# A GRU solved by sweeps: 92 items instead of 96, with the exact base one sweep earlier

**Trace summary.** The page is one execution under the profiler, slowest core; times in us unless marked ns, Lnnn a source line. Parts: engine busy times, 40 slices in busy tenths (PEclk is TensorE's granted clock), DMA queues, the critical chain, the costliest instruction groups (busy, mean ns, idle before and its releaser), DMA issues.

```text
span 241.6 us, 5247 instructions; the slowest of 8 cores (240.7 to 241.7 us)
## 1 busy us (share of the span) xinstructions
PE 232.2 (96%) x1744; PEld 187.1 (77%) x1744; DVE 187.8 (78%) x413; ACT 171.8 (71%) x503; POOL 118.1 (49%) x172
## 2 busy tenths in 40 slices
PE   8999999999999999999999999979999999999992
PEld 3223788888888888888888888867888888888781
DVE  3145972457768999999999979868888888888885
ACT  2016234657868887777778588988888888888982
POOL 2000002222224444444444349997777777777971
PEclk9999999999999999999999999999999999999997
DMA  6999940000000000000000000000000000000013
GB/s 139 287 319 328 339 163 0 0 3 1 0 0 3 0 3 3 4 0 0 3 0 4 0 4 0 0 3 1 3 1 0 4 0 4 0 3 0 0 49 130
DMA packets 3087, 10.87 MB, mean 45 GB/s; under 512 B 738, under 2 KB 738, under 8 KB 2804
## 3 DMA queue, kind: packets, MB, share of 16 engines
q1 hardware_dynamic: 2592, 10.49, 13.5%
q10 hardware_dynamic: 468, 0.05, 0.2%
HBM read 9.49 MB, written 1.05 MB: 44 GB/s over the span
## 4 chain that ended last, share of the span: by engine, by line
PE 63%; DVE 13%; ACT 5%; issue 4%; POOL 3%; ACTq 0%; POOLq 0%; DVEq 0%
PE p_rn L826 25%; PE p_z L826 12%; PE p_rn L796 12%; PE p_z L796 6%; PE p_rn L815 3%; PE p_rn L817 3%; DVE p_rn L608 2%; DVE p_rn L617 2%; DVE h L639 2%; PE p_rn L808 2%; PE p_z L808 2%; ACT y L398 1%; DVE wih_sb L593 1%; POOL d L323 1%; DVE xb L662 1%
## 5 line engine op out<-in xcount | busy, mean ns | idle before, releaser
L313 POOL TENSOR_TENSOR add<-wo_sb,x_sb 128x256 f32<-128x256 f32 x96 | 69.8, 728 | 69.8 <-ACT x_sb L433 50.2
L826 PE MATMUL p_rn<-d,whh 128*128 128x256 f16 x320 | 56.0, 273 | 2.9 <-POOL d L323 2.8
L826 PE MATMUL p_rn<-h,whh 128*128 128x256 f16 x320 | 54.8, 273 | 0.0
L433 ACT ACTIVATE x_sb<-p_rn 128x256 f32<-128x256 f32 x96 | 36.7, 383 | 12.3 <-DVE p_rn L605 4.4
L826 PE MATMUL p_z<-d,whh 128*128 128x256 f16 x160 | 43.6, 272 | 0.0
L826 PE MATMUL p_z<-h,whh 128*128 128x256 f16 x160 | 43.6, 272 | 0.0
L402 ACT ACTIVATE wk_sb<-p_rn 128x256 f32<-128x256 f32 x80 | 30.8, 385 | 14.7 <-PE p_rn L826 14.3
L617 DVE TENSOR_TENSOR p_rn<-p_rn,gi 128x256 f32<-128x256 f32 x88 | 38.0, 432 | 2.8
L826 PEld LDWEIGHTS p_rn<-d,whh 128*128 128x128 f16 x320 | 29.5, 98 | 11.5 <-POOL d L323 8.1
L639 DVE TENSOR_TENSOR_SCAN h<-p_z,h,add 128x256 f16<-128x256 f32 x48 | 35.8, 746 | 0.1
L826 PEld LDWEIGHTS p_rn<-h,whh 128*128 128x128 f16 x320 | 31.0, 98 | 4.2 <-DVE h L639 0.4
(11 more groups left out here) (158 smaller groups left out, 387.8 us busy)
## 6 DMA issues: line engine op xcount, KB each, us to landing
wih_sb<-w_ih SPq DMA_DIRECT2D x4, 768.0 KB, 16.9
whh_sb<-w_hh SPq DMA_DIRECT2D x4, 768.0 KB, 23.8
x_sb<-x SPq DMA_DIRECT2D x4, 256.0 KB, 4.6
wk_sb<-wkT SPq DMA_DIRECT2D x1, 1024.0 KB, 9.1
wo_sb<-woT SPq DMA_DIRECT2D x1, 1024.0 KB, 13.5
out<-xb SPq DMA_DIRECT2D x4, 256.0 KB, 2.1
q_b<-q ACTq DMA_DIRECT2D x1, 16.0 KB
rw_b<-rms_w ACTq DMA_DIRECT2D x1, 16.0 KB
```

Source lines behind the costliest of these rows:

```text
L313: pool.tensor_tensor(add[:, i % SLOTS, :], zc[:, i % SLOTS, :], nt[:, i % SLOTS, :], ALU.mult).then_inc(add_ready, 1)
L433: act.activation(nt[:, i % SLOTS, :], products_n(i), ACT.Tanh).then_inc(n_ready, 1)
L826: last = pe.matmul(places[g], whh16[:, h, columns(g)], states_of(i, h)[:, h, s], start=False, stop=(n == C - 1), skip_group_check=True)
```

**Starting point.**

- time, median of three: 243.6 us
- profiled execution, span of the slowest core: 241.6 us
- TensorE matmul busy: 232.2 us (96%)
- VectorE busy: 187.8 us (78%)
- ScalarE busy: 171.8 us (71%)
- GpSimd busy: 118.1 us (49%)
- mean granted TensorE clock of the cores: 0.994 to 0.998

**Computes.**

```python
def cell(h, x):
    i_r, i_z, i_n = split(x @ W_ih + b_ih)
    h_r, h_z, h_n = split(h @ W_hh + b_hh)
    r = sigmoid(i_r + h_r)
    z = sigmoid(i_z + h_z)
    n = tanh(i_n + r * h_n)
    return (1.0 - z) * n + z * h

x = x + layernorm(x + proj)      # first layer, per batch row [512, 512]
x = x + scan(cell, h0, x)        # 512 steps, 512 units
```

**Modification.** One coarse sweep fewer (four for five), one fine sweep more (five for four, where before the final one followed), and the repetition then ends after half a sweep more. The sweep list is input, 4 coarse, middle, 5 fine, and four items of an unnamed twelfth sweep, 92 items in all. The final items are now the last eight: chunks 2 and 3 of the last full sweep, and chunks 0 and 1 of the half sweep. `FAR` is four times as large. The banks of the output follow the new item numbers.

```diff
-N_COARSE = 5
-N_FINE = 4
+N_COARSE = 4
+N_FINE = 5
-FAR = 2.0 ** -12
+FAR = 2.0 ** -10
-SWEEPS = [INPUT] + [COARSE] * N_COARSE + [MID] + [FINE] * N_FINE + [FINAL]
+SWEEPS = [INPUT] + [COARSE] * N_COARSE + [MID] + [FINE] * N_FINE
...
-    TOTAL = ITEMS * len(SWEEPS)
+    TOTAL = ITEMS * len(SWEEPS) + ITEMS // 2
+    BEFORE_FINAL = TOTAL - ITEMS
...
-        out_banks = [p_z[1], p_z[2], p_rn[0], p_rn[1]]
+        out_banks = [p_z[(TOTAL - 5) % Z_BANKS], p_z[(TOTAL - 4) % Z_BANKS],
+                     p_rn[(TOTAL - 3) % RN_BANKS], p_rn[(TOTAL - 2) % RN_BANKS]]
+        sum_bank = p_z[(TOTAL - 3) % Z_BANKS]
...
         def kind(i):
-            return SWEEPS[i // ITEMS]
+            return FINAL if i >= BEFORE_FINAL else SWEEPS[i // ITEMS]
...
         def differs(i):
-            return kind(i) in (MID, FINE) or kind(i) == FINAL and chunk(i) < 2
+            return kind(i) in (MID, FINE) or kind(i) == FINAL and i < BEFORE_FINAL + ITEMS // 2
...
                 def far(i):
                     if kind(i) == FINAL:
-                        m, s = i % ITEMS, seg(i)
+                        m, s = i - BEFORE_FINAL, seg(i)
+                        act.wait_ge(d_ready, (i if differs(i) else i - ITEMS) + 1 - ITEMS * SWEEPS.index(MID))
                         if m == 0:
-                            act.wait_ge(d_ready, ITEMS * (N_FINE + 1))
                             act.wait_ge(steps_far, 2)
                         if m >= 2:
                             act.wait_ge(far_ready, m - 1)
-                        act.activation(far_sq[:, m % 2, :], d16[i // ITEMS % 2][:, chunk(i), s], ACT.Square,
+                        act.activation(far_sq[:, m % 2, :], d16[len(SWEEPS) % 2][:, chunk(i), s], ACT.Square,
                                        accum_out=far_n[:, m:m + 1]).then_inc(far_ready, 1)
```

More of the change, by code:

```diff
@@ L195, in chunk @@
             return ORDER[i % ITEMS][1]
-        def count(kinds, i):
-            return sum(kind(j) in kinds for j in range(i + 1))
         def same_sweep(i, h):
@@ L235, in states_out @@
                 return h_fin
-            return h16[(k + 1) % 2] if SWEEPS[k + 1] in (COARSE, MID) else h_cur
+            return h16[(k + 1) % 2] if k < N_COARSE + 1 else h_cur
         def steps(*lags):
@@ L449, in squared @@
                     if kind(i) == FINAL:
-                        m = i % ITEMS
+                        m = i - BEFORE_FINAL
                         act.wait_ge(moved_ready, m + 1)
@@ L679, in _ @@
                 dve.wait_ge(still_sum, 1)
-                dve.tensor_reduce(still_all[:], p_z[3][0:1, 0:2 * ITEMS], AXX, ALU.add).then_inc(still_read, 1)
+                dve.tensor_reduce(still_all[:], sum_bank[0:1, 0:2 * ITEMS], AXX, ALU.add).then_inc(still_read, 1)
                 dve.wait_ge(still_read, 1)
@@ L841, in _ @@
                     if n == N // SEGS:
-                        warm(WARM[6], p_rn[0])
+                        warm(WARM[6], out_banks[2])
                     if n % 2 == 0:
@@ L852, in _ @@
                 pe.wait_ge(far_within, 1)
-                pe.matmul(p_z[3][0:1, 0:2 * ITEMS], ones_col[:], still_n[:], start=True, stop=True
+                pe.matmul(sum_bank[0:1, 0:2 * ITEMS], ones_col[:], still_n[:], start=True, stop=True
                           ).then_inc(still_sum, 1)
```

**Estimate beforehand.** The prediction took TensorE to set the pace from the first coarse sweep on. Removing 12.3 us of coarse items and adding 7.3 us of fine ones gave 5.0 us less: 238.6 us, range 237.6 to 239.4 us.

**Effect.** The edit saved 1.7% of the run time.

The changed kernel takes 239.5 us (median of four, 239.4 to 240.13), where the kernel before takes 243.7 us in the same series (243.54 to 243.87): 4.2 us less, a ratio of 0.983 with a 95% interval of 0.981 to 0.984. The forecast was 238.6 us with 237.6 to 239.4: the direction is right, the time lies 0.09 us outside the range, and 0.8 us of the forecast gain of 5.0 us is missing.

The account below looks back on a forecast made before the run.

Parts of the forecast that it names:

- The main cause of the gain: On TensorE, eight coarse items removed save 12.3 us and four added fine items cost 7.3 us, net 5.0 us less.
- The pace of the removed sweep: In the coarse part, each removed item counts 1.535 us, TensorE's pace, not the last coarse sweep's 1.64 us.
- this case: If VectorE sets the pace in the removed coarse sweep too, the net gain is 13.2 - 7.3 = 5.9 us.
- the tail keeps its form: At the end, the last two items of each time half still release two output blocks each; no change in time named.
- the new wait on ScalarE: Before ScalarE's squares, the wait follows differences that should be ready well before it; no cost named.
- The rival, slower through the data: State movement or larger differences exceed their limits; the float32 loop adds at least 41 us, above 280 us; chance slower 0.07.

**Why the direction was right and the time just outside the range.**

**The main cause of the gain was right, and its size too.** The kernel repeats sweeps over the states in items, one for 256 time steps and 128 units. The change takes away eight coarse items and adds four fine ones, all of it work of TensorE, which sets the pace there. The main cause of the 4.2 us is this difference: on the profiled cores the coarse part became 12.26 us shorter (12.3 forecast), and four fine items at the unchanged pace of 1.829 us took 7.3 us back. That is 4.9 us of the 5.0 us forecast. With all 96 items kept and eight of them made fine instead of coarse, the kernel took 246.35 us, and the median core 2.3 us more than before (by the same paces, 8 x 0.294 = 2.35 us).

**The pace of the removed sweep.** The forecast took 1.535 us for an item and not the 1.64 us at which the last coarse sweep runs, since that sweep, with its extra VectorE work for the middle sweep, only moves. This was right: with 1.64 us the coarse part would have been 8 x 1.64 = 13.1 us shorter, and it was 12.26 us. The forecast wrote 13.2 us and a net of 5.9 us for this case; its own rows give 13.1 and 5.8.

**The step that failed: "the tail keeps its form".** The forecast put the tail, from the last items to the flag that decides on the float32 loop, at no change. Its work is the same, but it is 0.28 us longer on every core. ScalarE's last squaring of the states' movement (L454 before, L453 after) started 0.37 us after the VectorE count that it waits for, against 0.09 us before. The forecast had only asked whether the new wait on ScalarE, ahead of the squares of the differences, would be satisfied in time. It was, and that was not the point. With this wait left out for the last four of the eight final items the gap fell to 0.09 us; with such waits added to the kernel before it stayed at 0.09 us; with them left out but three instructions added ahead of ScalarE's first activation, so that the wait for the count and the squaring behind it stood again at places 691 and 692 of ScalarE's stream, as in the changed kernel, it was 0.37 us; with all waits in and the stream one place longer it was 0.09 us. So the place of this wait and its activation in the stream makes the 0.28 us, and the change happened to put them there. What is special about that place was not found, nor whether the delay has a length of its own: with it the squaring always started 0.03 to 0.04 us behind VectorE's next count. The new wait costs a stream position because it becomes an instruction: leaving out four took the page's count from 5117 to 5113. The Trainium skill (Perfetto Trace Analysis, Identifying Dependency Chains) says that instructions which wait for several engines may get wait instructions put ahead of them, and these counts agree. The Trainium skill (Runtime: NRT & Kernel Launch, Instruction fetch mechanics) says that an engine fetches its instructions in blocks, and that crossing into the next is mostly hidden. The traces show no fetch at that moment: in the changed kernel no packet of the instruction queues falls between 3 us before the squaring and 0.5 us after its start, on any core, and none does so with the late waits left out, where the gap is 0.09 us.

**The other part of the miss: the slowest core.** The time is that of the slowest of eight cores. Within each core the change took 4.6 us away (169.2 us from the first coarse matmul to the end before, 164.6 us after), and the median core, averaged over executions, fell from 241.44 to 236.64 us, 4.8 us. The timed difference is 4.2 us with an interval of 3.8 to 4.6 us. The rest lies in how late the slowest core was: 1.29 us behind the median in the four executions of the changed kernel, 0.79 us in nine of the kernel before and 0.76 us in nineteen more of it. The forecast had read a single profile of the kernel before, where it was 0.3 us, and its range of 0.8 us upward had no room for that and a longer tail together. The time missed the range by 0.09 us, less than its own executions differ (239.4 to 240.13 us): without the longer tail the sum is 239.2 us, without the extra lateness of 0.5 us it is 239.0 us, and both lie inside. That this part is chance is the likeliest reading and is not proven.

**The rival, slower through the data, didn't come true, and the new limit is what kept it away.** It was that larger differences send the kernel into the float32 loop. With the old limit of 2^-12 on the sums of squared differences the changed kernel took 1021.3 us: all four cores with a batch row ran the float32 loop. The larger limit is therefore not a detail of the change; without it the same 92 items take 4.3 times as long. On these cores a sum lies between the old limit and the new one, four times as large; how near to the new one is not shown. The limit alone was to blame: with 2^-10 no loop ran, and the first pass of the loop found all states at rest. The forecast said "above 280 us", from matmuls of at least 41 us in a pass. That was the right side but a poor size: the pass took 98 us, with TensorE busy for 51.6 us of it at a mean granted clock of 0.78 and waiting for the other engines in the rest, and 682 us more went into the turns of the loop behind it.

**What to carry to other kernels.**

Count removed and added items by their pace in a stretch where one engine sets it, and check whether a slower last sweep is really the one that goes; that sum held within 0.1 us here. Before a looser tolerance is called harmless, run the new schedule with the old tolerance: a guarded fallback hides a cliff, and its price includes every idle turn of its loop. When some tenths of a microsecond appear in a tail, shift the stream by one instruction before blaming an added wait, and take the slowest core's spread from several executions, not from one profile.

**What was not expected of the hardware.**

- The same activation behind the same wait started 0.09 or 0.37 us after its release, depending on its place in the engine's stream: 0.37 at places 691 and 692, with and without the second waits, 0.09 at 688 and 689 and at 692 and 693. It was the same on all eight cores of every profile, within 0.01 us.
- A turn of the loop that only reads the flag and branches takes 1.33 us on all engines together: the first of the 512 loop branches on ScalarE starts at 333.7 us and the last at 1012.5 us, 511 turns in 678.8 us.
- While the loop idled and TensorE had no matmul from 340 to 985 us, its granted clock was at half, the lower level of 1.2 GHz. Windows of core 2 of that run, columns as in the heading line:

```profile
core 2: us, PE busy (x) PEld busy (x) DVE busy (x) ACT busy (x) POOL busy (x), PEclk, DMA share, GB/s
...
237.00:340.00 103.00, 51.16 (x98) 21.07 (x97) 23.20 (x38) 9.18 (x16) 10.09 (x8) 0.77 0.00 0
340.00:985.00 645.00, 0.00 (x0) 0.00 (x0) 0.00 (x0) 0.00 (x0) 0.00 (x0) 0.50 0.00 0
```
